# The first step of a split float32 kernel, multiplied in plain float32

**Profiler page.** One profiled execution on the slowest core, in us unless ns is written; L12 is line 12 of the kernel. 1 busy time (PEld: TensorE's weight loads), 2 busy tenths in 40 slices (PEclk: granted clock), 3 DMA queues, 4 the chain that ended last, 5 costly groups with the idle time before them and its releaser, 6 DMA issues.

```text
span 277.4 us, 3244 instructions
## 1 busy us (share of the span) xinstructions
PE 273.4 (99%) x1205; PEld 223.9 (81%) x1205; DVE 211.9 (76%) x214; ACT 161.5 (58%) x180; POOL 16.0 (6%) x22
## 2 busy tenths in 40 slices
PE   8999999999999999999999999999999999999995
PEld 3888888888888888888888888888888888888885
DVE  3865378999977686994960699989979999789253
ACT  2556532554454447757975997596496553789100
POOL 0000000000000000000123314600000000000000
PEclk9999999999999999999999999999999999999999
DMA  6999989724244898679799999999500000000034
GB/s 195 375 368 374 363 298 285 245 76 150 81 151 152 249 288 284 209 192 364 206 247 255 211 211 184 192 203 206 216 1 0 2 0 0 2 0 0 0 141 164
DMA packets 35535, 49.50 MB, mean 178 GB/s; under 512 B 2368, under 2 KB 25152, under 8 KB 35520
## 3 DMA queue, kind: packets, MB, share of 16 engines
q1 hardware_dynamic: 32496, 39.34, 43.2%
q0 software_dynamic: 2592, 9.44, 17.8%
q10 hardware_dynamic: 432, 0.52, 0.7%
HBM read 37.75 MB, written 2.10 MB: 144 GB/s over the span
## 4 chain that ended last, share of the span: by engine, by line
PE 99%; DVE 0%; issue 0%
PE psum L430 90%; PE psum L569 8%; PE psum L440 1%; DVE lin L1140 0%; DVE zeros L1011 0%
## 5 line engine op out<-in xcount | busy, mean ns | idle before, releaser
L430 PE MATMUL psum<-mov_hi,sta_hi 128*128 128x512 f32 x222 | 85.0, 389 | 0.0
L430 PE MATMUL psum<-mov_hi,sta_lo 128*128 128x512 f32 x222 | 84.9, 389 | 0.0
L430 PE MATMUL psum<-mov_lo,sta_hi 128*128 128x512 f32 x222 | 84.9, 389 | 0.0
L430 PEld LDWEIGHTS psum<-mov_hi,sta_hi 128*128 128x128 f32 x222 | 41.6, 188 | 9.4 <-issue 0.7
L430 PEld LDWEIGHTS psum<-mov_lo,sta_hi 128*128 128x128 f32 x222 | 41.6, 188 | 8.8
L430 PEld LDWEIGHTS psum<-mov_hi,sta_lo 128*128 128x128 f32 x222 | 41.6, 188 | 8.6 <-DVE sta_lo L1024 0.2
L430 PE MATMUL psum<-qm_hi,qs_hi 128*128 128x512 f32 x112 | 43.6, 389 | 0.0
L430 PE MATMUL psum<-qm_lo,qs_hi 128*128 128x512 f32 x112 | 43.6, 389 | 0.0
L430 PE MATMUL psum<-qm_hi,qs_lo 128*128 128x512 f32 x112 | 43.6, 389 | 0.0
L635 ACT CAST sta_hi<-w_raw 128x1024 fp32r<-128x1024 f32 x18 | 19.0, 1055 | 30.9 <-PE psum L430 22.9
L907 DVE TENSOR_TENSOR sta_lo<-w_raw,sta_hi 128x1024 fp32r<-128x1024 f32 x18 | 22.0, 1224 | 16.1 <-ACT sta_hi L635 16.1
(11 more groups left out here) (96 smaller groups left out, 346.2 us busy)
## 6 DMA issues: line engine op xcount, KB each, us to landing
x<-xT SPq DMA_DIRECT2D x22, 512.0 KB, 7.4
w_raw<-emb SPq DMA_DIRECT2D x34, 256.0 KB, 4.3
w_raw<-linT SPq DMA_DIRECT2D x34, 256.0 KB, 5.2
f<-emb SPq DMA_DIRECT2D x8, 512.0 KB, 7.8
x<-x POOLq DMA_DIRECT2D x8, 512.0 KB, 9.0
sig<-x POOLq DMA_DIRECT2D x4, 512.0 KB, 9.2
x<-sig POOLq DMA_DIRECT2D x4, 512.0 KB, 7.1
outT<-lin SPq DMA_DIRECT2D x7, 256.0 KB, 2.1
```

The costliest lines, as they stand in the source:

```text
L430: return nc.tensor.matmul(psum[:, bank, :], sta[:, st, d * P:(d + 1) * P], mov[:, mt, :], start=start, stop=stop, skip_group_check=skip)
```

**Old kernel.**

- time, median of 3 runs: 279.33 us (279.15 to 280.28)
- profiled execution, its own time: 279.17 us
- its span in the trace: 277.4 us
- TensorE matmul (PE) busy: 273.4 us, 99% of the span
- VectorE (DVE) busy: 211.9 us, 76%
- ScalarE (ACT) busy: 161.5 us, 58%
- chain of work that ended last: PE 99%

**Reference program.**

```python
sum_emb = x @ emb
sum_sq = x * x @ (emb * emb)
interaction = 0.5 * (sum_emb * sum_emb - sum_sq)
h = relu(interaction @ mlp1_w.T + mlp1_b)
y = (x @ linear_w.T + linear_b) + (h @ mlp2_w.T + mlp2_b)
```

**Patch.** All of step 0 is multiplied in plain float32 straight from the raw tiles: eight products in the order in which their operands are listed, instead of two plain ones and eighteen fp32r ones. The splitting of step 0's operands on ScalarE and VectorE is gone. The load of step 3 waits for the end of step 0 on TensorE instead of for the last rest of step 0's weights. The loads themselves, the warm-up and all later steps stay. (Declarations of semaphores are left out below.)

```diff
...
@@ -297,8 +289,7 @@
                 elif n == RING + 1:
                     sp.wait_ge(w1_halves_lo, 2)
                 elif n == RING:
-                    sp.wait_ge(w0_lo_ready, 3)
-                    sp.wait_ge(e0_used, 1)
+                    sp.wait_ge(step_done, 1)
                 i, j = divmod(n, STEPS)
                 for op, (kh, nh) in enumerate(W_BLOCKS[i]):
                     k = kh * 8 + 2 * j
@@ -324,8 +315,8 @@
 
             sp.dma_start(x[:, A12 * 8, :], xT[8, :, 0:NB]).then_inc(x0_loaded[0], 16)
-            sp.dma_start(w_raw[0][:, 0, NH:], linT[8, :, 0:NH]).then_inc(l0_loaded, 16)
-            sp.dma_start(w_raw[0][:, 1, 0:NH], emb[9, :, 0:NH]).then_inc(e1_loaded, 16)
+            sp.dma_start(w_raw[0][:, 0, NH:], linT[8, :, 0:NH]).then_inc(w0_loaded[0][1], 16)
+            sp.dma_start(w_raw[0][:, 1, 0:NH], emb[9, :, 0:NH]).then_inc(w0_loaded[1][0], 16)
 
             for t in range(2):
                 sp.dma_start(x[:, A12 * 8 + 2 + t, :], xT[10 + t, :, 0:NB]).then_inc(x1_loaded[t], 16)
@@ -442,28 +433,12 @@
 
             SET = BANK_SET[PB] * DT
 
-
-            pe.wait_ge(x0_loaded[0], 16)
-            pe.wait_ge(e0_loaded, 16)
-            for d in range(2):
-                mm = product(SET + d, w_raw[0], 0, d, x, A12 * 8, start=True)
-            mm.then_inc(e0_used, 1)
-            for n, (t, half) in enumerate(((0, 1), (1, 0), (1, 1))):
-                pe.wait_ge(x0_hi_ready, t + 1)
-                pe.wait_ge(w0_hi_ready, n + 1)
-                for d in (2 * half, 2 * half + 1):
-                    product(SET + d, sta_hi[0], t, d, mov_hi[0], t, start=t == 0)
-                if t == 0:
-                    pe.wait_ge(x0_lo_ready, 1)
+            for t in range(2):
+                pe.wait_ge(x0_loaded[t], 16)
+                for half in range(2):
+                    pe.wait_ge(w0_loaded[t][half], 16)
                     for d in (2 * half, 2 * half + 1):
-                        product(SET + d, sta_hi[0], t, d, mov_lo[0], t)
-                pe.wait_ge(w0_lo_ready, n + 1)
-                for d in (2 * half, 2 * half + 1):
-                    product(SET + d, sta_lo[0], t, d, mov_hi[0], t)
-                if t == 1:
-                    pe.wait_ge(x0_lo_ready, 2)
-                    for d in (2 * half, 2 * half + 1):
-                        mm = product(SET + d, sta_hi[0], t, d, mov_lo[0], t)
+                        mm = product(SET + d, w_raw[0], t, d, x, A12 * 8 + t, start=t == 0)
             mm.then_inc(step_done, 1)
@@ -763,15 +738,9 @@
                     eng.wait_ge({QE: z2_summed, QC: z1_summed, QF: z3_summed, QD: z4_summed}[i][j], 16)
                 nc.scalar.copy(qm_hi[m % Q_RING][:], q_source(m)).then_inc(qx_hi_ready, 1)
 
-            eng.dma_start(w_raw[0][:, 0, 0:NH], emb[8, :, 0:NH]).then_inc(e0_loaded, 16)
+            eng.dma_start(w_raw[0][:, 0, 0:NH], emb[8, :, 0:NH]).then_inc(w0_loaded[0][0], 16)
             eng.dma_start(x[:, A12 * 8 + 1, :], xT[9, :, 0:NB]).then_inc(x0_loaded[1], 16)
-            eng.dma_start(w_raw[0][:, 1, NH:], linT[9, :, 0:NH]).then_inc(l1_loaded, 16)
-            eng.wait_ge(l0_loaded, 16)
-            nc.scalar.copy(sta_hi[0][:, 0, NH:], w_raw[0][:, 0, NH:]).then_inc(w0_hi_ready, 1)
-            eng.wait_ge(e1_loaded, 16)
-            nc.scalar.copy(sta_hi[0][:, 1, 0:NH], w_raw[0][:, 1, 0:NH]).then_inc(w0_hi_ready, 1)
-            eng.wait_ge(l1_loaded, 16)
-            nc.scalar.copy(sta_hi[0][:, 1, NH:], w_raw[0][:, 1, NH:]).then_inc(w0_hi_ready, 1)
+            eng.dma_start(w_raw[0][:, 1, NH:], linT[9, :, 0:NH]).then_inc(w0_loaded[1][1], 16)
             for t in range(2):
                 eng.wait_ge(w1_landed[t], 32)
                 nc.scalar.copy(sta_hi[1][:, t, :], w_raw[0][:, 2 + t, :]).then_inc(w1_halves_hi, 1)
@@ -1010,28 +979,6 @@
 
             nc.vector.memset(zeros[:], 0.0).then_inc(zeros_ready, 1)
 
-            def first_x_hi(t):
-                dve.wait_ge(x0_loaded[t], 16)
-                nc.vector.tensor_copy(mov_hi[0][:, t, :], x[:, A12 * 8 + t, :]).then_inc(x0_hi_ready, 1)
-
-            def first_x_lo(t):
-                dve.wait_ge(x0_hi_ready, t + 1)
-                nc.vector.tensor_tensor(mov_lo[0][:, t, :], x[:, A12 * 8 + t, :], mov_hi[0][:, t, :].bitcast(F32),
-                                        ALU.subtract).then_inc(x0_lo_ready, 1)
-
-            def first_w_lo(n, t, c0, c1):
-                dve.wait_ge(w0_hi_ready, n)
-                nc.vector.tensor_tensor(sta_lo[0][:, t, c0:c1], w_raw[0][:, t, c0:c1],
-                                        sta_hi[0][:, t, c0:c1].bitcast(F32), ALU.subtract).then_inc(w0_lo_ready, 1)
-
-            first_x_hi(0)
-            first_x_lo(0)
-            first_x_hi(1)
-            first_w_lo(1, 0, NH, NB)
-            first_w_lo(2, 1, 0, NH)
-            first_x_lo(1)
-            first_w_lo(3, 1, NH, NB)
-
 
             for t in range(2):
                 dve.wait_ge(x1_loaded[t], 16)
```

More of the change, by code:

```diff
@@ L136, in build @@
         x0_loaded = [sem(f"x0_loaded{t}") for t in range(2)]
[L137 to L144, removed]
+        w0_loaded = [[sem(f"w0_loaded{t}{half}") for half in range(2)] for t in range(2)]
         x1_loaded = [sem(f"x1_loaded{t}") for t in range(2)]
@@ L151, in build @@
         w1_halves_lo = sem("w1_halves_lo")
-        w0_lo_ready = sem("w0_lo_ready")
         zeros_ready = sem("zeros_ready")
```

**Effect.** About level: a run takes 0.39% more time than it did.

The changed kernel takes 280.63 us, the median of 8 runs (280.21 to 281.47), against 279.52 us for the kernel before (8 runs, 279.15 to 280.28): a ratio of 1.0039, 95% interval 1.0026 to 1.0052, or 0.7 to 1.5 us more. The profiled execution took 280.37 us, with a span of 278.6 us against 277.4 us.

What follows compares the result with a forecast made beforehand. TensorE, busy for 99% of the span, was taken as the bound everywhere: eighteen fp32r products out (4.23 us) and six plain ones in (5.28 us) make 1.05 us more, forecast 280.4 us, range 279.8 to 281.2 us.

Steps and rivals of the forecast that it cites:

- The forecast added 1.05 us: Step 0 on TensorE: eighteen fp32r products out, 4.23 us, six plain ones in, 5.28 us, so 1.05 us longer.
- six plain products at 0.88 us: Step 0 on TensorE: records 0.44 us apart make one plain product 0.88 us, the six added ones 5.28 us.
- 4.23 us for the eighteen fp32r ones: Step 0 on TensorE: the fp32r products from 6.13 to 10.36 us, 0.235 us each, are taken out.
- no worth: ScalarE and VectorE: the splitting work taken off them is worth nothing by itself, as TensorE is busy for 99%.
- at most 0.15 us: Old step 0 on TensorE: waiting for split parts was at most 0.15 us, all that the change can win.
- the forecast's strongest way to a slower outcome: Late load of step 3 stalls TensorE another microsecond, giving 281.4 us; slower by over 0.5% got 0.27.
- a delay of up to 2.7 us: Load of step 3: let go at about 11.4 us instead of 8.7 us; earlier queued loads make the real delay smaller.
- a margin of 3.3 us: Step 3: rests ready at 19.0 us, step begins at 22.3 us after the change; the later load fits by about 0.6 us.

**Why the prediction was right.**

The forecast was 280.4 us (279.8 to 281.2), slower by 0.4%; measured were 280.63 us and a ratio of 1.0039 (1.0026 to 1.0052), both within it.

**The cause is the price of a plain float32 product on TensorE.** A plain product of 128 x 128 by 128 x 512 is two records, 0.429 us each, 0.86 us in all; three fp32r products that replace it take 3 x 0.227 = 0.68 us. Six products were exchanged, so step 0 needs 1.06 us more. With a warm-up of 18 matmuls in both kernels, after which no plain record is slow, the stretch from the first product to step 2 took 11.25 us before and 12.32 us after: 1.07 us. With step 1 made plain too, in a kernel in which no load had to wait for it, eight more products added 1.43 us to step 1 (6.86 us for 5.43 us), the same price per product. That kernel took 281.75 us, 0.70% above the kernel before (0.52% to 0.87%); the price of both steps, less the 0.20 us of waits saved in step 0, is 2.29 us or 0.82%.

The Trainium skill, page "FP8 and Floating Point Precision", section "TensorE Precision Notes", says that true FP32 makes four passes through the array. This case agrees: 0.86 us is 4.0 times the 0.215 us at which the warm-up matmuls of the same width follow one another at the full pace, while an fp32r product (0.227 us) costs little more than one of them.

**The size came out closer than the working behind it.** The forecast added 1.05 us: six plain products at 0.88 us, less 4.23 us for the eighteen fp32r ones, a stretch in which it counted the waits for split parts as well. Like for like the traces give 0.86 us, the price of 1.06 us less 0.20 us of waits. The forecast was 0.13 us too high for the plain products, because its 0.88 us came from four records of which the first was longer, and it missed 0.06 us of waiting ahead of the fp32r products. That its 1.05 us lies so near the measured 1.11 us between the medians is in part luck.

**TensorE alone sets the end.** The forecast gave the work taken off VectorE (3.2 us) and ScalarE (1.3 us) no worth. The chain of waits after the change is TensorE for 99%, and step 2 begins 1.23 us later while the span grows by 1.2 us. With the splitting put back and its results unread, the kernel took 280.86 us (280.17 to 282.0), which the runs do not tell from the change's 280.63 us. All that the splitting had cost TensorE were waits of 0.20 us inside the old step 0; the forecast had at most 0.15 us.

**The late load did not stall TensorE.** This was the forecast's strongest way to a slower outcome. It reckoned with a delay of up to 2.7 us against a margin of 3.3 us. The load of step 3 was issued 3.0 us later (11.73 us for 8.71 us), but the last rest of step 3 came only 0.4 us later, 3.1 us before step 3 began. With a wait for the end of step 0 put into the kernel before, and nothing else changed, the time was 279.42 us against 279.32 us. The mechanism exists, though: with step 1 plain and the load of step 4 held until the end of step 1, the kernel took 284.96 us. The loads behind it came so late that TensorE stood for 2.5 us, at step 8, four steps after the one whose load was held. With the weights of step 1 elsewhere and that load free, the time was 281.75 us.

**What the forecast left out** is the slow pace at the start. The first record took 0.93 us in the changed kernel's trace and 0.50 us before. Price and saved waits make 0.86 us together, the medians differ by 1.11 us, and the interval (0.7 to 1.5 us) holds both. Part of the remaining 0.25 us may be that the 0.20 us of waits are not always there to be saved: with the long warm-up, where TensorE came to step 0 later, it waited for nothing. Whether the rest is chance or belongs to the change stays open. For chance speaks that in the pair with the long warm-up the slow pace lasted 0.49 us longer in one trace than in the other, before TensorE had run any instruction that differs. For the change speaks that the three traces with two plain products have a short slow start, and the five with eight or more a longer one, and that the lowest times of the pair with the long warm-up lie 1.50 us apart, where the price alone is 1.07 us. One trace of each kernel does not decide it.

**What to carry to other kernels.**

Where TensorE has no idle time, a change is priced by the distance between the starts of its records, taken at the same pace for both forms: a plain float32 product of 512 columns is 0.86 us here, three split ones 0.68 us. Relief for other engines counts only as far as TensorE was waiting for them: all that more plain products at the start could save here were the waits for split parts, 0.20 us against a price of 1.06 us. A record that ran while the start was still slow does not belong in such a price. A wait in a queue that issues loads holds up all loads behind it, and its cost can appear several steps later (here 2.5 us, four steps on), so the margin of the later steps has to be read too.

**What the runs showed of the hardware.**

TensorE starts at half its pace, and the profile's clock column does not show it. The column gives 1.00 for the first 4 us, where the warm-up matmuls of 512 columns start 0.43 us apart, which is 1.2 GHz; later in the long warm-up they start 0.215 us apart, 2.4 GHz. The record in the trace files has no entry ahead of the rise (two of the eight files have none at all), and the column counts that stretch as full. All that TensorE had done before the clock rose was the warm-up, and in some traces one to three plain records, which then took up to 0.99 us instead of 0.43 us. The moment varied between traces: 4.13, 4.53 and 4.62 us in the three with two plain products, 5.03, 5.11 and 6.61 us in three of those with more; in the two without a record the long plain records end at 6.0 and 6.7 us. The Trainium skill, page "TensorE: Matmul & The Clock Gate", section "What's actually happening", says that what raises the clock runs freely and does not start over with the kernel, so that the moment differs between runs. The pair with the long warm-up agrees in that the rise came 0.49 us later in one of the two, on the same instructions.

A plain float32 product appears as two matmul records with a weight load of 0.19 us each, and the loads hide behind the matmuls: the 0.429 us from start to start do not change with the number of records in a row (15, and 29 with step 1 plain).
